# Layer-norm roots by a power on GpSimd instead of a Newton iteration on VectorE, with the norms applied three blocks sooner

## The chip, the cores and the metric

One core of a Trainium2 chip runs one decoder layer. The metric is the time of one execution in microseconds (us) on the device. The engines are named as in the profile: PE (TensorE, the matmuls), ACT (ScalarE), DVE (VectorE), POOL (GpSimd) and SP, which here only issues transfers. The kernel before takes 452.65 us, the median of three executions (452.16 to 453.39).

## What is computed

```python
x = _layernorm(x + attention(x))          # 1024 rows, 128 columns, 16 heads of 8
x = _layernorm(x + gelu(x @ ctx.T) * (x @ ctx.T) @ ctx)   # ctx: 6404 rows, 128 columns
x = _layernorm(x + experts(x))            # 8 experts, the best 2 of 8 weighted per row

def _layernorm(x, eps=1e-05):
    return (x - mean(x)) / sqrt(var(x) + eps)
```

The rows are worked on in two halves of 512, so each of the three norms is taken twice: six norms in all. A half is four tiles of 128 rows; a norm therefore needs only 128x4 inverse square roots.

## The kernel before, in words

Every engine has its own list of instructions, written out by hand in `build`, and semaphores order them between engines. There is no scheduler: what stands ahead on an engine runs first.

The work has these stages. First the attention of both halves, in 64 steps (up to about 206 us in the trace). Then the crossing: 102 blocks, numbered k (51 for each half of the rows; 50 blocks of 128 context rows and one of 4). Then 16 passes over the experts (8 for each half), and a tail in which the last norm is finished and written out.

A block k of the crossing goes over four engines:

- PE computes three matmuls of 512 columns into a bank (lines 929 to 931, `cross`), which need `hid` of block k-3 to be done, and then three matmuls that add block k-4 to the result (lines 942 to 944, `cross_sum`), which need `hid_lo` of block k-4.
- ACT applies the gelu to the bank (line 666), and rounds `hid` of block k-1 (line 650, `hid_hi`).
- DVE multiplies gelu and bank (line 1304, `hid`). In odd blocks it also subtracts for block k-1 (line 1290, `hid_lo` of the even blocks).
- POOL does the same subtraction for the odd blocks (line 550), after ACT has rounded that block, which is during block k+1 of DVE. It has nothing else to do in this stage.

Other work is threaded into the blocks at fixed numbers. Every fifth block from 14 to 69, PE turns a piece of the experts' weights (line 957), ACT copies it, and up to block 50 DVE subtracts for it a block later (line 1297). The attention norm of the second half (the first crossing stretch, 224 to 240 us) is taken in blocks 12 to 22, with `PROJ[1]` = 9, and the crossing norm of the first half (the second stretch, 296 to 310 us) in blocks 58 to 69, with `ACC` = 55. After it comes the routing of that half to the experts (310 to 346 us, blocks 72 to 86): many small operations on DVE and one exponential on ACT.

One norm on DVE is `norm_stats` (4 BN_STATS, 4 BN_AGGR), `norm_start` (2 operations: add eps, first guess by an integer operation), `norm_newton` three times (3 operations each) and `norm_apply` (4 TENSOR_SCALAR of 128x128, line 1167). All 11 root operations work on 128x4, each waiting for the one ahead of it. In the crossing they are spread: `norm_start` in block 5, one round in each of blocks 6 to 8, and `norm_apply` in block 9 after `PROJ[1]` or `ACC`. PE turns the normed rows (line 706, `rows_to_T`) three blocks after `norm_apply`, between `cross` and `cross_sum` of that block, and everything behind it on PE waits with it.

The other four norms are: the attention norm of the first half, inside the attention steps; the crossing norm of the second half and the last norm of the first half, inside the experts; and the last norm of the second half, in the tail.

Of the kernel before, what the change touches and what calls it, by code (L numbers as in the profile page):

```python
# [49 lines left out]
XJ = FB + 1  # L50
XA = 2 * XJ
WARM_UP = 2
NEWTON = 3
LAG = 4
WT_CHUNKS = NE + NE // 2

# [39 lines left out]
def builds_by_pool(b):  # L96

    return b - 1
# [79 lines left out]
def build(nc, x, ctx, qkv_w, qkv_b, proj_w, proj_b, gate_w, w13, w2, out):  # L178
# [10 lines left out]
    with stack:  # L189
        def sb(name, shape, dt, scope=stack):  # L190
            return scope.enter_context(nc.sbuf_tensor(name, shape, dt))
# [13 lines left out]
        norm_s = sb("norm_s", [P, 4, HB], f32)  # L205
# [178 lines left out]
        down_taken = sem("down_taken")  # L384
        last_sum = sem("last_sum")
        normed = sem("normed")
        stored = sem("stored")

        block = stack.enter_context(nc.Block())
# [33 lines left out]
        def _(pool):  # L423
# [16 lines left out]
            nc.gpsimd.tensor_copy(ident_r[:, :], ident[:, :]).then_inc(constants_set, 1)  # L440
            nc.gpsimd.memset(v_strip[:, :, :, D + 1:VS], 0.0).then_inc(constants_set, 1)
            nc.gpsimd.memset(v_strip[:, :, :, D:D + 1], 1.0).then_inc(constants_set, 1)
            for mask, n in ((lt4, 4), (lt8, NE)):
                link(nc.gpsimd.memset(mask[:, :, :], 1.0))
                nc.gpsimd.affine_select(out=mask[:, :, :], in_=mask[:, :, :], compare_op=ALU.is_ge, fill=0.0, base=-1,
                                        pattern=[[1, n], [-1, n]], channel_multiplier=0).then_inc(masks_made, 1)

            def part_stack(b):

                w, g, th = build_of(b)  # L450
                pool.wait_ge(score_done, build_tile(b) + 1)
                if b == 2:
                    pool.wait_ge(rows_marked, 1)
                link(nc.gpsimd.tensor_scalar(high_p[:, :], full[:, b % FULLS, :], low_rows_of[:, w:w + 1], 1.0,
                                             ALU.mult, ALU.mult))
                nc.gpsimd.tensor_tensor((q_st, k_st)[w][:, g, halves[th]], full[:, b % FULLS, :], high_p[:, :].bitcast(f32),
                                        ALU.subtract).then_inc(built_p, 1)
                pool.wait_ge(built_p, builds_by_pool(b))

            def bias_values(n):  # L460

# [80 lines left out]
            for c in range(7, CTX_CHUNKS):  # L542
                split_rows(c)
            split_max(7)

            for k in range(XA):
                if k % 2 == 1:
                    rows = FR if k % XJ == FB else P
                    pool.wait_ge(xa_high, k + 1)
                    nc.gpsimd.tensor_tensor(hid_lo[0:rows, k % 4, :], hid[0:rows, k % 3, :],  # L550
                                            hid_hi[0:rows, k % 4, :].bitcast(f32), ALU.subtract).then_inc(xa_low[1], 1)

        @block.scalar
        def _(sc):
# [106 lines left out]
            for k in range(XA):  # L661
                rows = FR if k % XJ == FB else P
                sc.wait_ge(xa_ready, k + 1)
                if k >= 2:
                    sc.wait_ge(xa_hid, k - 1)
                nc.scalar.activation(gelu[0:rows, k % 2, :], cross_bank(k)[0:rows, :], ACT.Gelu_apprx_tanh).then_inc(xa_gelu, 1)  # L666
                if k == 1:
                    take_pv(UNITS - 1)
                if k:
                    high(k - 1)  # L670
                w = weight_chunk_at(k)
                if w is not None:
                    sc.wait_ge(wt_ready, w + 1)
                    dst, at = (w13_T_hi, w) if w < NE else (w2_T, w - NE)
                    nc.scalar.copy(dst[:, 512 * at:512 * (at + 1)], weight_bank).then_inc(wt_taken, 1)
                if k == ACC:
                    take_acc(0)
                if k == ACC + 17:
                    router_exp(0)
            high(XA - 1)  # L680
            take_acc(1)
# [10 lines left out]
        def _(pe):  # L692
# [284 lines left out]
            for k in range(XA + LAG):  # L977
                if k < XA:
                    cross(k)
                if k == 0:  # L980
                    weighted_sums(STEPS - 1, 0)
                    weighted_sums(STEPS - 1, 1)
                if k == PROJ[1] - 3:
                    attend_rows(UNITS - 1)
                if k == LAG:
                    pe.wait_ge(pv_taken, UNITS)
                if k == PROJ[1]:
                    attended_T(1)
                if k == PROJ[1] + 3:
                    project(1)  # L990
                if k == PROJ[1] + 12:
                    rows_to_T(1, 2)
                    x1_jobs.append(jobs[0])
                w = weight_chunk_at(k)
                if w is not None:
                    weight_transposes(w)
                if k == ACC + 3:
                    crossed_rows(0)
                if k == ACC + 12:
                    rows_to_T(0, 3)  # L1000
                if k == ACC + 17:
                    router_logits(0)
                if k >= LAG:
                    cross_sum(k - LAG)
# [50 lines left out]
        @block.vector  # L1055
        def _(ve):
            V = nc.vector
            links, jobs = [0], [0]

            def link(ins):  # L1060

# [75 lines left out]
            def norm_stats(th):  # L1137
# [3 lines left out]
                link(last)  # L1141
                for b in range(HB):
                    last = V.bn_aggr(mean_var[:, b, :], stats[:, b, :])
                link(last)

            def norm_start():

                var, r = norm_s[:, 0, :], norm_s[:, 1, :]
                link(V.tensor_scalar(var, mean_var[:, :, 1], EPS, None, ALU.add))
                link(V.tensor_scalar(r.bitcast(i32), var.bitcast(i32), -0.5, float(0x5F3759DF), ALU.mult, ALU.add))  # L1150

            def norm_newton():

                var, r, t, t2 = (norm_s[:, i, :] for i in range(4))
                link(V.scalar_tensor_tensor(out=t, in0=r, scalar=-0.5, in1=r, op0=ALU.mult, op1=ALU.mult))
                link(V.tensor_tensor(t2, t, var, ALU.mult))
                link(V.scalar_tensor_tensor(out=r, in0=t2, scalar=1.5, in1=r, op0=ALU.add, op1=ALU.mult))

            def norm_root():
                norm_start()  # L1160
                for _ in range(NEWTON):
                    norm_newton()

            def norm_apply(th):
                for b in range(HB):
                    tb = HB * th + b
                    last = V.tensor_scalar(x_rows[:, tb, :], pre_norm[:, tb, :], mean_var[:, b, 0:1], norm_s[:, 1, b:b + 1],
# [23 lines left out]
            for n in range(STEPS):  # L1191
# [5 lines left out]
                if n == PROJ[0] + 1:  # L1197
                    add_projected(0)
                    norm_stats(0)
                if n == PROJ[0] + 3:  # L1200
                    norm_root()
                if n == PROJ[0] + 4:
                    norm_apply(0)
                if n == PROJ[0] + 6:
# [94 lines left out]
            for k in range(XA):  # L1299
# [16 lines left out]
                    add_projected(1)  # L1316
                if k == PROJ[1] + 4:
                    norm_stats(1)
                if k == PROJ[1] + 5:
                    norm_start()  # L1320
                if k in range(PROJ[1] + 6, PROJ[1] + 6 + NEWTON):
                    norm_newton()
# [4 lines left out]
                if k == PROJ[1] + 13:  # L1327
# [6 lines left out]
                if k == ACC + 5:  # L1334
                    norm_start()
                if k in range(ACC + 6, ACC + 6 + NEWTON):
                    norm_newton()
                if k == ACC + 9:
                    norm_apply(0)
                if k == ACC + 12:  # L1340
                    take_x2(0)
                if k == ACC + 13:
                    high_x2(0)
                if k == ACC + 14:
                    low_x2(0)
# [6 lines left out]
                if k == ACC + 24:  # L1352
                    mask_groups()
                if k == ACC + 26:
                    beats(masked, NE)
                if k == ACC + 28:
                    ties(lt8[:, :, :], NE)
                if k == ACC + 30:
                    rank(rank8, NE)
                if k == ACC + 31:  # L1360
                    route_experts(0)

            def hidden(u):
# [21 lines left out]
            for m in range(2 * NE):  # L1385
# [4 lines left out]
                    norm_stats(1)  # L1390
                if m:
                    add_expert(m - 1)
                if m == 1:
                    norm_root()
                if m == 2:
                    norm_apply(1)
                if m == 3:
# [17 lines left out]
                if m == NE + 2:  # L1415
                    norm_root()
                if m == NE + 3:
                    norm_apply(0)

# [13 lines left out]
            norm_root()  # L1433
            norm_apply(1)


# [20 lines left out]
```

## Time and profile before

| | |
|---|---|
| median of three executions | 452.65 us |
| the profiled execution | 451.91 us, of which its span is 450.2 us |
| PE busy | 429.6 us (95%) |
| DVE busy | 355.5 us (79%) |
| ACT busy | 313.7 us (70%) |
| POOL busy | 155.2 us (34%) |
| granted TensorE clock, mean | 0.994 |
| chain that ended last | PE 75%, DVE 15%, ACT 5%, issue 4%, POOL 1% |

The span runs from the first to the last instruction; the 1.7 us around it are start and end of the execution. The busy share of PE is high in all stages, so a shorter time has to come from the few places where PE waits, or from the tail, where PE has finished.

### The profile page before, as it was taken

What the parts mean: (1) busy time and instruction counts of PE and PEld (TensorE: products, weight loads), DVE (VectorE), ACT (ScalarE), POOL (GpSimd) and SP (SyncE); (2) the same over time, 40 slices, a digit from 0 to 9 for tenths busy, and PEclk for the clock granted to TensorE, in tenths of its full rate; (3) what the DMA queues carried; (4) which work ended last, traced back from release to release, by engine and by line L of the source; (5) the groups of instructions that cost most, each with busy time, mean ns of one, the idle gap of its engine ahead of it and who ended that gap; (6) DMA issues with size and microseconds to landing.
All of it is one profiled execution on the core that took longest, in us unless ns stands there. A gap on an engine that the chain in (4) does not pass through costs nothing.

```text
span 450.2 us, 7833 instructions
## 1 busy us (share of the span) xinstructions
PE 429.6 (95%) x2915; PEld 277.0 (62%) x2915; DVE 355.5 (79%) x625; ACT 313.7 (70%) x571; POOL 155.2 (34%) x168
## 2 busy tenths in 40 slices
PE   8899999999999999999999999999989999999992
PEld 6453444444434344435877887787866868988882
DVE  5998887888999999245799777789799748678756
ACT  3638988888989898889668878877966852332220
POOL 5736035522683554002433444343433520000000
PEclk9999999999999999999999999999999999999997
DMA  7300000000000000003300300000000000000000
GB/s 271 102 1 0 3 2 1 1 1 2 0 1 1 1 2 1 1 1 95 95 0 0 95 1 1 1 0 2 1 0 1 0 0 3 1 0 1 24 1 23
DMA packets 6862, 8.37 MB, mean 19 GB/s; under 512 B 1572, under 2 KB 5160, under 8 KB 6824
## 3 DMA queue, kind: packets, MB, share of 16 engines
q1 hardware_dynamic: 6264, 7.61, 5.3%
q8 instruction: 23, 0.38, 0.4%
q10 hardware_dynamic: 560, 0.26, 0.2%
q14 instruction: 15, 0.12, 0.1%
HBM read 7.35 MB, written 0.52 MB: 17 GB/s over the span
## 4 chain that ended last, share of the span: by engine, by line
PE 75%; DVE 15%; ACT 5%; issue 4%; POOL 1%; POOLq 0%; DVEq 0%; ACTq 0%
PE psum L848 15%; PE psum L834 13%; PE psum L1031 6%; DVE hid L1304 4%; PE psum L929 3%; PE psum L1016 3%; PE psum L1018 3%; PE psum L1017 3%; PE psum L930 3%; PE psum L942 3%; PE psum L931 3%; PE psum L943 3%; PE psum L944 3%; DVE neg_max L1110 3%; PE psum L749 2%
## 5 line engine op out<-in xcount | busy, mean ns | idle before, releaser
L1110 DVE TENSOR_REDUCE neg_max<-psum 128x2 f32<-128x1024 f32 x128 | 149.2, 1220 | 16.4 <-PE psum L803 15.5
L636 ACT ACTIVATE probs<-psum 128x512 f32<-128x512 f32 x256 | 135.1, 597 | 18.1 <-PE psum L834 15.5
L550 POOL TENSOR_TENSOR hid_lo<-hid,hid_hi 128x512 fp32r<-128x512 f32 (+1 forms) x51 | 66.4, 1302 | 117.5 <-ACT hid_hi L650 117.5
L1304 DVE TENSOR_TENSOR hid<-gelu,psum 128x512 f32<-128x512 f32 (+1 forms) x102 | 69.4, 685 | 29.4 <-ACT gelu L666 25.0
L848 PE MATMUL psum<-probs,v_strip 128*32 128x256 f32 x1024 | 81.6, 391 | 2.1 <-ACT o_T L628 1.4
L650 ACT CAST hid_hi<-hid 128x512 fp32r<-128x512 f32 (+1 forms) x102 | 62.8, 616 | 17.1 <-DVE hid L1304 16.2
L666 ACT ACTIVATE gelu<-psum 128x512 f32<-128x512 f32 (+1 forms) x102 | 61.1, 599 | 18.2 <-PE psum L931 17.6
L834 PE MATMUL psum<-q_st,k_st 32*128 32x512 f32 x256 | 72.9, 495 | 0.4 <-ACT full L581 0.4
L834 PEld LDWEIGHTS psum<-q_st,k_st 32*128 32x128 f32 x256 | 32.2, 181 | 51.6 <-ACT probs L636 25.1
L803 PE MATMUL psum<-k_st,q_st 32*128 32x512 f32 x232 | 57.2, 494 | 0.7 <-DVE q_st L1100 0.5
L687 ACT ACTIVATE silu<-psum 128x512 f32<-128x512 f32 x32 | 19.0, 598 | 48.0 <-PE psum L1018 48.0
L942 PE MATMUL psum<-hid_hi,ctx_hi 128*128 128x512 f32 (+1 forms) x102 | 42.3, 415 | 0.6 <-POOL hid_lo L550 0.4
L848 PEld LDWEIGHTS psum<-probs,v_strip 128*32 128x32 f32 x1024 | 20.2, 108 | 35.5 <-issue 17.9
L944 PE MATMUL psum<-hid_lo,ctx_hi 128*128 128x512 f32 (+1 forms) x102 | 40.4, 396 | 0.0
L943 PE MATMUL psum<-hid_hi,ctx_lo 128*128 128x512 f32 x100 | 39.6, 396 | 0.0
L1290 DVE TENSOR_TENSOR hid_lo<-hid,hid_hi 128x512 fp32r<-128x512 f32 (+1 forms) x51 | 35.3, 692 | 0.9 <-ACT hid_hi L650 0.3
L1031 PEld LDWEIGHTS psum<-w_T,act 128*128 128x128 f32 x256 | 30.9, 192 | 1.4
L1031 PE MATMUL psum<-w_T,act 128*128 128x128 f32 x256 | 31.0, 275 | 0.0
L1369 DVE TENSOR_TENSOR act<-silu,psum 128x512 f32<-128x512 f32 x32 | 21.3, 686 | 11.2 <-ACT silu L687 6.7
L1016 PE MATMUL psum<-x_T_hi,w_T_hi 128*128 128x512 f32 x64 | 26.7, 418 | 0.0
L1018 PE MATMUL psum<-x_T_hi,w_T_lo 128*128 128x512 f32 x64 | 25.3, 395 | 0.0
L1017 PE MATMUL psum<-x_T_lo,w_T_hi 128*128 128x512 f32 x64 | 25.2, 395 | 0.0
(163 smaller groups left out, 651.4 us busy)
## 6 DMA issues: line engine op xcount, KB each, us to landing
ctx_rows<-in_ctx SPq DMA_DIRECT2D x5, 640.0 KB, 8.9
w_rows<-in_L_ffn_w_weight SPq DMA_DIRECT2D x1, 1024.0 KB, 5.8
x_rows<-in_x SPq DMA_DIRECT2D x2, 256.0 KB, 4.2
out<-x_rows SPq DMA_DIRECT2D x2, 256.0 KB, 2.3
wqkv<-in_L_attn_qkv_w ACTq DMA_DIRECT2D x1, 192.0 KB, 3.5
bias_v<-in_L_attn_qkv_b ACTq DMA_DIRECT2D x1, 64.0 KB, 7.1
wproj<-in_L_attn_proj_w SPq DMA_DIRECT2D x1, 64.0 KB, 9.5
bias_p<-in_L_attn_proj_b SPq DMA_DIRECT2D x1, 64.0 KB, 9.8
```

The lines of the kernel that those rows point to most:

```text
L550: nc.gpsimd.tensor_tensor(hid_lo[0:rows, k % 4, :], hid[0:rows, k % 3, :], hid_hi[0:rows, k % 4, :].bitcast(f32), ALU.subtract).then_inc(x ...
L636: nc.scalar.activation(probs[:, n % 2, hh, :], bank, ACT.Exp, scale=SCALE).then_inc(score_done, 1)
L650: nc.scalar.copy(hid_hi[0:rows, k % 4, :], hid[0:rows, k % 3, :]).then_inc(xa_high, 1)
L666: nc.scalar.activation(gelu[0:rows, k % 2, :], cross_bank(k)[0:rows, :], ACT.Gelu_apprx_tanh).then_inc(xa_gelu, 1)
L803: last = mm(slot[:, halves[n]], q_st[rows, g, at:at + P], k_st[rows, g, halves[kh]], start=True, stop=True)
L834: mm(bank, k_st[rows, g, P * kb:P * (kb + 1)], q_st[rows, g, halves[half]], start=True, stop=True).then_inc(score_ready, 1)
L848: last = mm(pv_bank[VW * hh:VW * hh + VS, cols], v_strip[:, kb, GH * g + hh, :], probs[:, n % 2, hh, cols], start=(kb == 0 and part == 0), ...
L942: mm(acc_banks[th], hi, hid_hi[0:rows, k % 4, :], start=(j == 0), stop=False)
L944: mm(acc_banks[th], hi, hid_lo[0:rows, k % 4, :], start=False, stop=(j == FB)).then_inc(xa_summed, 1)
L1031: last = mm(rows, act[:, 2 * (m % 2) + ib, P * b:P * (b + 1)], w2_T[:, (2 * e + ib) * C:(2 * e + ib + 1) * C], start=(ib == 0), stop=(ib = ...
L1110: V.tensor_reduce(neg_max[:, u, kh, b, 2 * p:2 * (p + 1)], slot.rearrange("p (h k) -> p h k", h=2), axis=AX.X, op=ALU.max, negate=True).th ...
L1304: V.tensor_tensor(hid[0:rows, k % 3, :], gelu[0:rows, k % 2, :], cross_bank(k)[0:rows, :], ALU.mult).then_inc(xa_hid, 1)
```

## The change

The root moves to POOL: `x + eps` by a TENSOR_SCALAR and a power of -0.5 by a TENSOR_TENSOR, both on 128x4, with a semaphore from DVE (`spread_known`) and one back (`root_made`). `norm_start`, `norm_newton` and `norm_root` go. In the crossing the steps after the root come three blocks sooner: `norm_apply`, `rows_to_T` on PE, the rounding of the turned rows, and for the first half the whole routing, with its exponential on ACT and its logits on PE. POOL makes the six roots at fixed places of its list: after its last work for the attention, after the odd blocks 13 and 59 (the `if` stands in the even blocks 14 and 60), and three at the end.

```diff
+            link(nc.gpsimd.memset(minus_half[:, :], -0.5))
...
+            def root(n):
+
+                pool.wait_ge(spread_known, n + 1)
+                link(nc.gpsimd.tensor_scalar(norm_s[:, 0, :], mean_var[:, :, 1], EPS, 1.0, ALU.add, ALU.mult))
+                nc.gpsimd.tensor_tensor(norm_s[:, 1, :], norm_s[:, 0, :], minus_half[:, :], ALU.pow).then_inc(root_made, 1)
...
             split_max(7)
+            root(0)
...
+                if k == PROJ[1] + 5:
+                    root(1)
+                if k == ACC + 5:
+                    root(2)
+            for n in range(3, 6):
+                root(n)
...
-                if k == ACC + 17:
+                if k == ACC + 14:
                     router_exp(0)
...
-                if k == PROJ[1] + 12:
+                if k == PROJ[1] + 9:
                     rows_to_T(1, 2)
...
-                if k == ACC + 12:
+                if k == ACC + 9:
                     rows_to_T(0, 3)
-                if k == ACC + 17:
+                if k == ACC + 14:
                     router_logits(0)
...
-                link(last)
...
+                last.then_inc(spread_known, 1)
 
             def norm_apply(th):
+                norms[0] += 1
+                ve.wait_ge(root_made, norms[0])
...
-                if k == PROJ[1] + 5:
-                    norm_start()
-                if k in range(PROJ[1] + 6, PROJ[1] + 6 + NEWTON):
-                    norm_newton()
+                if k == PROJ[1] + 6:
+                    norm_apply(1)
                 if k == PROJ[1] + 9:
-                    norm_apply(1)
-                if k == PROJ[1] + 12:
                     slot = high_x1(1)
...
-                if k == ACC + 17:
-                    route_shift()
-                if k == ACC + 20:
                     route_softmax(0)
-                if k == ACC + 22:
+                if k == ACC + 19:
                     route_groups()
...
-            link(last)
-            norm_root()
+            last.then_inc(spread_known, 1)
             norm_apply(1)
```

The list of DVE around the attention norm of the second half, from the first Newton round of block 15 on (`norm_s` holds the roots, `x_rows` the normed rows), is before:

```order
L1156 TENSOR_TENSOR norm_s<-norm_s 128x4
L1157 SCALAR_TENSOR_TENSOR norm_s<-norm_s 128x4
L1304 TENSOR_TENSOR hid<-gelu,psum 128x512
L1155 SCALAR_TENSOR_TENSOR norm_s<-norm_s 128x4
L1156 TENSOR_TENSOR norm_s<-norm_s 128x4
L1157 SCALAR_TENSOR_TENSOR norm_s<-norm_s 128x4
L1304 TENSOR_TENSOR hid<-gelu,psum 128x512
L1290 TENSOR_TENSOR hid_lo<-hid,hid_hi 128x512
```

The same place now, from the statistics in block 13 on:

```order
L1156 BN_STATS stats<-pre_norm 128x6 x4
L1159 BN_AGGR mean_var<-stats 128x2 x4
L1302 TENSOR_TENSOR hid<-gelu,psum 128x512 x2
L1288 TENSOR_TENSOR hid_lo<-hid,hid_hi 128x512
L1295 TENSOR_TENSOR w_T_lo<-psum,w_T_hi 128x512
L1167 TENSOR_SCALAR x_rows<-pre_norm,mean_var,norm_s 128x128 x4
L1302 TENSOR_TENSOR hid<-gelu,psum 128x512 x2
L1288 TENSOR_TENSOR hid_lo<-hid,hid_hi 128x512
```

The 11 root operations are gone from DVE, and the norm is applied in block 15, behind a `hid_lo` and a weight subtraction, where before it stood in block 18 behind a `hid` alone.

POOL's list, from the end of its work for the attention on (`m_pad` is its last step there), is now:

```order
L484 CAST m_pad<-neg_max 128x16
L485 TENSOR_TENSOR m_pad<-neg_max,m_pad 128x16
L466 TENSOR_SCALAR norm_s<-mean_var 128x4
L467 TENSOR_TENSOR norm_s<-norm_s,minus_half 128x4
L560 TENSOR_TENSOR hid_lo<-hid,hid_hi 128x512 x7
L466 TENSOR_SCALAR norm_s<-mean_var 128x4
L467 TENSOR_TENSOR norm_s<-norm_s,minus_half 128x4
L560 TENSOR_TENSOR hid_lo<-hid,hid_hi 128x512 x23
```

Before, the 51 `hid_lo` followed `m_pad` without a break; now the second root stands between the `hid_lo` of blocks 13 and 15, and the third between those of blocks 59 and 61.

The routing on DVE, at the softmax over the experts' scores (`small`, `router`), was before:

```order
L1304 TENSOR_TENSOR hid<-gelu,psum 128x512 x2
L1290 TENSOR_TENSOR hid_lo<-hid,hid_hi 128x512
L1260 TENSOR_REDUCE small<-router 128x4
L1261 RECIPROCAL small<-small 128x4
L1262 TENSOR_TENSOR router<-router,small 128x32
L1304 TENSOR_TENSOR hid<-gelu,psum 128x512 x2
L1290 TENSOR_TENSOR hid_lo<-hid,hid_hi 128x512
```

and is now:

```order
L1288 TENSOR_TENSOR hid_lo<-hid,hid_hi 128x512
L1302 TENSOR_TENSOR hid<-gelu,psum 128x512
L1258 TENSOR_REDUCE small<-router 128x4
L1259 RECIPROCAL small<-small 128x4
L1260 TENSOR_TENSOR router<-router,small 128x32
L1302 TENSOR_TENSOR hid<-gelu,psum 128x512
L1288 TENSOR_TENSOR hid_lo<-hid,hid_hi 128x512
```

Three blocks are an odd number, so the step moves from behind DVE's `hid_lo` (an odd block) to behind a `hid` alone (an even block). The same happens to the four routing steps after it.

## Rows read from the trace of the kernel before

**Rows 1.** Busy time by stretch: us, then PE, PEld, DVE, ACT, POOL (instructions), clock, DMA.
```profile
224.00:240.00 16.00, 15.17 (x70) 11.54 (x69) 14.49 (x38) 10.61 (x20) 5.49 (x5) 1.00 0.00 0
...
296.00:310.00 14.00, 13.09 (x62) 10.13 (x61) 13.01 (x34) 9.90 (x18) 4.39 (x4) 1.00 0.00 0
310.00:346.00 36.00, 33.47 (x147) 25.87 (x146) 32.32 (x61) 26.66 (x49) 14.59 (x11) 1.00 0.01 2
...
366.00:441.00 75.00, 75.00 (x460) 65.67 (x459) 52.98 (x166) 23.70 (x37) 0.00 (x0) 1.00 0.02 5
```

**Rows 2.** PE in order of time, first crossing stretch: start us, us, engine, line, operation.
```profile
230.05 0.40 PE L929 MATMUL psum<-x1a_T_hi,ctx_T_hi 128*128 128x512 f32 x1
...
231.45 0.40 PE L929 MATMUL psum<-x1a_T_hi,ctx_T_hi 128*128 128x512 f32 x1
...
234.02 0.60 PE L957 MATMUL psum<-ident,w_rows_a 128*128 128x128 f32 x4
...
234.37 0.47 PE L942 MATMUL psum<-hid_hi,ctx_hi 128*128 128x512 f32 x1
...
238.29 0.63 PE L706 MATMUL psum<-ident,x_rows 128*128 128x128 f32 x4
```

**Rows 3.** PE in order of time, second crossing stretch.
```profile
302.40 0.40 PE L929 MATMUL psum<-x1b_T_hi,ctx_T_hi 128*128 128x512 f32 x1
...
309.06 0.63 PE L706 MATMUL psum<-ident,x_rows 128*128 128x128 f32 x4
```

**Rows 4.** DVE in order of time, first crossing stretch.
```profile
230.32 0.69 DVE L1297 TENSOR_TENSOR w_T_lo<-psum,w_T_hi 128x512 fp32r<-128x512 f32 x1
230.93 1.11 DVE L1155 SCALAR_TENSOR_TENSOR norm_s<-norm_s 128x4 f32<-128x4 f32 x1
...
237.03 1.11 DVE L1167 TENSOR_SCALAR x_rows<-pre_norm,mean_var,norm_s 128x128 f32<-128x128 f32 x4
```

**Rows 5.** POOL in order of time, first crossing stretch (blocks 13 and 15).
```profile
227.49 1.29 POOL L550 TENSOR_TENSOR hid_lo<-hid,hid_hi 128x512 fp32r<-128x512 f32 x1 [2.40 <-ACT hid_hi L650]
230.73 1.29 POOL L550 TENSOR_TENSOR hid_lo<-hid,hid_hi 128x512 fp32r<-128x512 f32 x1 [1.95 <-ACT hid_hi L650]
```

**Rows 6.** ACT in order of time: rounding of blocks 14 and 15.
```profile
228.83 0.62 ACT L650 CAST hid_hi<-hid 128x512 fp32r<-128x512 f32 x1
...
230.04 0.61 ACT L650 CAST hid_hi<-hid 128x512 fp32r<-128x512 f32 x1
```

**Rows 7.** POOL and DVE in order of time, second crossing stretch.
```profile
298.88 1.30 POOL L550 TENSOR_TENSOR hid_lo<-hid,hid_hi 128x512 fp32r<-128x512 f32 x1 [2.39 <-ACT hid_hi L650]
...
299.67 0.54 DVE L1149 TENSOR_SCALAR norm_s<-mean_var 128x4 f32<-128x4 f32 x1
```

**Rows 8.** DVE groups by form, 310 to 346 us: busy us, mean ns | idle.
```profile
L1249 DVE TENSOR_TENSOR pair<-pair 128x256 f32<-128x256 f32 x1 | 1.6, 1556 | 0.0
...
L1243 DVE TENSOR_TENSOR pair<-router 128x256 f32<-128x256 f32 x1 | 0.4, 418 | 0.0
```

**Rows 9.** DVE hands a small result to POOL, in order of time.
```profile
180.67 0.18 DVE L1120 TENSOR_TENSOR neg_max<-neg_max 128x16 f32<-128x16 f32 x1
...
180.91 0.21 POOL L475 CAST m_pad<-neg_max 128x16 fp32r<-128x16 f32 x1 [6.81 <-DVE neg_max L1120]
181.20 0.23 POOL L476 TENSOR_TENSOR m_pad<-neg_max,m_pad 128x16 fp32r<-128x16 f32 x1
```

**Rows 10.** The tail on DVE in order of time.
```profile
443.73 0.38 DVE L1431 BATCH_NORM_AGGREGATE mean_var<-stats 128x2 f32<-128x6 f32 x4
444.14 0.17 DVE L1149 TENSOR_SCALAR norm_s<-mean_var 128x4 f32<-128x4 f32 x1
...
446.33 1.11 DVE L1167 TENSOR_SCALAR x_rows<-pre_norm,mean_var,norm_s 128x128 f32<-128x128 f32 x4
```

**Rows 11.** The attention norm of the first half: DVE, and PE that uses it.
```profile
194.07 1.12 DVE L1167 TENSOR_SCALAR x_rows<-pre_norm,mean_var,norm_s 128x128 f32<-128x128 f32 x4
...
199.94 0.66 PE L706 MATMUL psum<-ident,x_rows 128*128 128x128 f32 x4
```

More of the change, by code:

```diff
@@ L52 @@
 WARM_UP = 2
-NEWTON = 3
 LAG = 4
@@ L204, in build @@
         mean_var = sb("mean_var", [P, HB, 2], f32)
-        norm_s = sb("norm_s", [P, 4, HB], f32)
+        norm_s = sb("norm_s", [P, 2, HB], f32)
+        minus_half = sb("minus_half", [P, HB], f32)
         whole = ExitStack()
@@ L386, in build @@
         normed = sem("normed")
+        spread_known = sem("spread_known")
+        root_made = sem("root_made")
         stored = sem("stored")
@@ L1057, in _ @@
             V = nc.vector
-            links, jobs = [0], [0]
+            links, jobs, norms = [0], [0], [0]
             def link(ins):
@@ L1143, in norm_stats @@
                     last = V.bn_aggr(mean_var[:, b, :], stats[:, b, :])
-                link(last)
[L1146 to L1159, printed above, removed]
-                norm_start()
-                for _ in range(NEWTON):
-                    norm_newton()
+                last.then_inc(spread_known, 1)
             def norm_apply(th):
+                norms[0] += 1
+                ve.wait_ge(root_made, norms[0])
                 for b in range(HB):
@@ L1199, in _ @@
                     norm_stats(0)
-                if n == PROJ[0] + 3:
-                    norm_root()
                 if n == PROJ[0] + 4:
@@ L1318, in _ @@
                     norm_stats(1)
-                if k == PROJ[1] + 5:
-                    norm_start()
-                if k in range(PROJ[1] + 6, PROJ[1] + 6 + NEWTON):
-                    norm_newton()
+                if k == PROJ[1] + 6:
+                    norm_apply(1)
                 if k == PROJ[1] + 9:
-                    norm_apply(1)
-                if k == PROJ[1] + 12:
                     slot = high_x1(1)
-                if k == PROJ[1] + 13:
+                if k == PROJ[1] + 10:
                     low_x1(1, slot)
@@ L1333, in _ @@
                     norm_stats(0)
[L1334 to L1337, printed above, removed]
+                if k == ACC + 6:
+                    norm_apply(0)
                 if k == ACC + 9:
-                    norm_apply(0)
-                if k == ACC + 12:
                     take_x2(0)
-                if k == ACC + 13:
+                if k == ACC + 10:
                     high_x2(0)
+                if k == ACC + 11:
+                    low_x2(0)
                 if k == ACC + 14:
-                    low_x2(0)
+                    route_shift()
                 if k == ACC + 17:
-                    route_shift()
-                if k == ACC + 20:
                     route_softmax(0)
-                if k == ACC + 22:
+                if k == ACC + 19:
                     route_groups()
-                if k == ACC + 24:
+                if k == ACC + 21:
                     mask_groups()
-                if k == ACC + 26:
+                if k == ACC + 23:
                     beats(masked, NE)
+                if k == ACC + 25:
+                    ties(lt8[:, :, :], NE)
+                if k == ACC + 27:
+                    rank(rank8, NE)
                 if k == ACC + 28:
[L1357 to L1360, printed above, removed]
                     route_experts(0)
@@ L1392, in _ @@
                     add_expert(m - 1)
-                if m == 1:
-                    norm_root()
                 if m == 2:
@@ L1414, in _ @@
                     norm_stats(0)
-                if m == NE + 2:
-                    norm_root()
                 if m == NE + 3:
```

1 line of the change is left out of this document (removed).

## The prediction

> **What bounds the kernel now.** I read the busy times by stretch first. With the experts PE is busy 75.00 us of 75.00; in the two crossing stretches with a norm 0.83 and 0.91 us are missing, and in the routing stretch 2.53 us [rows 1]. In the chain of waits these three stretches, and the tail, are where DVE stands in place of PE. So the question is what each of them loses, and to which DVE operations.
>
> In the first crossing stretch, blocks 17 and 18 start 1.40 us apart on PE (230.05, 231.45), so three matmuls take 0.70 us [rows 2]. The `cross` of block 18 has thus issued by 232.15, and the turning of the normed rows starts at 238.29. Between them stand six triples (6 x 0.70 = 4.20) and one set of weight transposes (234.02 to 234.37, with the slower matmul behind it 0.44): 4.64 us of work in 6.14. **PE loses 1.50 us** there. In the second stretch the `cross` of block 64 starts at 302.40 and has issued by 303.10, the turning starts at 309.06 [rows 3], and the same 4.64 us stand between: **1.32 us are lost**.
>
> The cause is visible on DVE. A root operation of four columns took 1.11 us, from 230.93 to 232.04 [rows 4]; POOL's `hid_lo` of block 15 ran from 230.73 to 232.02 [rows 5]. In the second stretch an add of eps at 299.67 took 0.54 us, to 300.21, and POOL's `hid_lo` of block 59 ended at 300.18 [rows 7]. DVE waited for POOL's instruction each time, though no semaphore stood between them. The Trainium skill, "SBUF — State Buffer", section "Who interferes with whom", names this: VectorE's second port pair is shared with GpSimd, as an exclusive lock for a whole instruction, taken by a VectorE instruction with two SBUF inputs or in a two-port mode. These rows agree.
>
> **The tail.** The statistics end at 444.11 (443.73 + 0.38), and the norm is applied from 446.33 [rows 10]: 2.22 us for 11 operations, all on the path to the end. Now two hand-overs and two POOL operations stand there. DVE's small result ended at 180.85 and POOL started at 180.91, so 0.06 for a hand-over; a POOL operation on 16 columns took 0.21 and 0.23, with 0.08 for the linked wait between [rows 9]. The one price that the trace lacks is **P, the power**. It isn't below 0.23, the two-input POOL operation on 16 columns [rows 9]; the same kind on 512 columns took 1.29 [rows 5], and I take that as the other end, since four columns leave room there for over a hundred times the arithmetic of a subtraction. A power is several operations per column, but only on four columns, so I stay near the small row and double it: P = 0.45. The path is 0.06 + 0.23 + 0.08 + 0.45 + 0.06 = 0.88: **gain 1.34** (1.56 with P = 0.23, 0.49 with 1.29).
>
> **First crossing stretch.** The DVE time that goes is more than the 1.50 us that PE can get back, so I follow block 15. POOL ends block 13 at 228.78 [rows 5]; the statistics are done before that. The add takes it to 229.03, the power runs from 229.11 to 229.56. DVE has no root operations in block 14 now, so its `hid_lo` of block 14 waits for ACT's rounding, which ends at 229.45 [rows 6], and then for the power until 229.56: 0.09 us. It and the weight subtraction take 0.60 each (230.32 to 230.93 [rows 4]), so the norm could be applied from 230.76. ACT's rounding of block 15 isn't earlier than now, since PE sets it; POOL starts that `hid_lo` at 230.73 [rows 5]. That is a tie within 0.03 us. `norm_apply` is a TENSOR_SCALAR with one SBUF input, as the add of eps that waited in [rows 7], so I let it wait for POOL to 232.02; it ends 1.11 us later at 233.13 [rows 4], and PE turns the rows 0.15 later, as now (238.14 to 238.29 [rows 2, 4]): 233.28. PE was ready at 232.15, loses 1.13 in place of 1.50, and nothing behind it is late: **gain 0.37**. If DVE wins the tie the norm ends at 231.87 and PE loses nothing: 1.50.
>
> **Second crossing stretch.** POOL ends block 59 at 300.18 [rows 7], the add ends at 300.41. No weight subtraction stands on DVE here. Its `hid_lo` of block 60 starts at about 300.43, and the power, due at 300.49, waits for it to about 301.10, then runs to 301.55. The norm is applied from 301.61. POOL's `hid_lo` of block 61 is due two blocks after that of block 59, at 298.88 + 2.80 = 301.68. This time DVE is ahead by 0.07; the norm ends at 302.72, PE is ready at 303.10: **gain 1.32**. If POOL wins, the norm starts at 302.98, ends at 304.09, PE turns at 304.24, a loss of 1.14: gain 0.18.
>
> **Routing.** Nothing is removed here, but seven of the eight steps move from odd blocks, behind DVE's `hid_lo`, to even ones, where POOL's `hid_lo` starts just as DVE is done with `hid`. The exponential with its table loads on ACT moves in front of the rounding of an odd block, whose `hid_lo` is POOL's, so that one comes late to PE. Today such waits are there too: one operation took 1556 ns where another of its shape took 418 [rows 8]. By parity alone I can't say which placing is better. At best the 2.53 us that PE misses [rows 1] shrink by some 1.5; at worst one more wait of 1.14 (1556 - 418) reaches PE. I take **0**.
>
> **What costs nothing.** The first norm has slack: it is applied by 195.19 and PE uses it at 199.94 [rows 11], 4.75 us later. The roots inside the experts are behind a PE that is full [rows 1]. The constant -0.5 is set before POOL's first wait for ACT. Behind the second root on POOL waits the `hid_lo` of block 15, which PE needs four blocks later; a root of under 1.5 us is done before that is due.
>
> **Sum.** 1.34 + 0.37 + 1.32 + 0 = 3.03, so 448.9 us for the profiled execution of 451.91. It lies 0.74 under the median of 452.65; from the median the forecast is **449.6 us**.
>
> **Rivals.**
>
> *The lock takes both stretches.* POOL also wins in the second stretch (0.18), and routing loses 1.14: 1.34 + 0.37 + 0.18 - 1.14 = 0.75, so 451.9. For it: both leads are under 0.1 us, and four TENSOR_SCALARs in a row give POOL gaps to enter. The rule of the Trainium skill ("SBUF — State Buffer", section "Who interferes with whom") says just this: whichever starts first holds the pair for its whole instruction, so a root on POOL is itself one more holder.
>
> *The lock takes neither*, or the four operations of the norm don't need it: 1.56 + 1.50 + 1.32 + some of routing's 1.5 = 4.4 to 5.9, so 446.8 to 448.3. For it: no row shows this form of TENSOR_SCALAR beside POOL work.
>
> *The power is slow*, the one that ends slower. The tail gains 1.79 - P. In the first stretch P stands in front of DVE's `hid_lo`, and all behind it is late by P - 0.36, then waits for POOL: gain about 1.2 - P; in the second likewise about 0.9 - P. The sum 3.9 - 3P turns at P = 1.3, the upper row. At P = 3 it is -5.1: 457.8. For it: no row has a power; against: four columns only. The Trainium skill, "GPSIMD Engine Reference", section "Instruction dispatch", has a first call of freshly loaded code pay about 6 us once. If that holds for this power, the first root pays it, and its slack of 4.75 and the 2.2 us of the old root would nearly hide it; no run here shows it.
>
> *It doesn't do what it says* only if POOL reached a root late; it waits for DVE in all six places, except behind blocks 13 and 59, which is in the sums.
>
> **Chances.** Forecast 0.45; lock in both 0.20; in neither 0.18; slow power 0.17. A change under 0.3% (1.36 us) can't be told from none in this kernel. The first and third are faster, of the second a third; the slow power splits into 0.04 near the turn and 0.13 slower. Faster 0.70, same 0.17, slower 0.13. The range reaches from the lock-free case with part of the routing's gain, 447.0, to the power at its upper row, 453.0.
>
> **What would show it.** In the profile after: the power's duration on POOL; the time from the last BN_AGGR to `norm_apply` in the tail (0.9 us); whether TENSOR_SCALAR on `x_rows` has a longest duration near 1.3 us, which is the lock; PE's missing time by stretch, near 0.4 and 0 in place of 0.83 and 0.91, and 2.5 in routing. The prediction is wrong if the power takes over 1 us, or if routing's missing time moves by more than 1.5 us.

## The result, and the profile after

The changed kernel takes **450.02 us** (median of 4 executions, 449.57 to 450.54) against 452.50 for the kernel before (452.16 to 453.39, on the same chip): a ratio of 0.9942, 95% interval 0.9925 to 0.9960, so 2.5 us or 0.55% faster. The forecast was 449.6, and faster. Its profiled execution took 450.1 us with a span of 448.4, the clock 0.994 as before.

Busy time by stretch, columns as in [rows 1]:

```profile
224.00:240.00 16.00, 15.50 (x74) 12.34 (x73) 14.65 (x31) 11.22 (x21) 7.74 (x7) 1.00 0.01 2
296.00:310.00 14.00, 13.55 (x64) 10.88 (x63) 12.35 (x27) 10.43 (x20) 6.94 (x7) 1.00 0.01 1
310.00:346.00 36.00, 34.10 (x148) 25.79 (x147) 31.63 (x60) 27.79 (x50) 14.32 (x11) 1.00 0.00 1
366.00:439.00 73.00, 73.00 (x448) 64.08 (x447) 48.73 (x140) 23.11 (x36) 2.41 (x4) 1.00 0.02 5
```

PE still misses 0.50 and 0.45 us in the two crossing stretches. Fixed windows mislead where the second trace is shifted, so I measure by the program: the start of `cross` for blocks 16, 30, 62, 69, 95 and 101 on PE, before and then after.

```profile
228.65 0.40 PE L929 MATMUL psum<-x1a_T_hi,ctx_T_hi 128*128 128x512 f32 x1
...
251.50 0.39 PE L929 MATMUL psum<-x1a_T_hi,ctx_T_hi 128*128 128x512 f32 x1
...
299.60 0.40 PE L929 MATMUL psum<-x1b_T_hi,ctx_T_hi 128*128 128x512 f32 x1
...
311.61 0.39 PE L929 MATMUL psum<-x1b_T_hi,ctx_T_hi 128*128 128x512 f32 x1
...
352.86 0.39 PE L929 MATMUL psum<-x1b_T_hi,ctx_T_hi 128*128 128x512 f32 x1
...
361.18 0.40 PE L929 MATMUL psum<-x1b_T_hi,ctx_T_hi 128*4 128x512 f32 x1
```

```profile
229.21 0.40 PE L945 MATMUL psum<-x1a_T_hi,ctx_T_hi 128*128 128x512 f32 x1
...
251.20 0.40 PE L945 MATMUL psum<-x1a_T_hi,ctx_T_hi 128*128 128x512 f32 x1
...
299.36 0.40 PE L945 MATMUL psum<-x1b_T_hi,ctx_T_hi 128*128 128x512 f32 x1
...
310.62 0.39 PE L945 MATMUL psum<-x1b_T_hi,ctx_T_hi 128*128 128x512 f32 x1
...
351.78 0.40 PE L945 MATMUL psum<-x1b_T_hi,ctx_T_hi 128*128 128x512 f32 x1
...
360.18 0.39 PE L945 MATMUL psum<-x1b_T_hi,ctx_T_hi 128*4 128x512 f32 x1
```

Blocks 16 to 30 (the first stretch) took 22.85 and now 21.99: 0.86 gained. Blocks 62 to 69 (the second): 12.01 and 11.26, 0.75 gained. Blocks 69 to 95 (routing): 41.25 and 41.16, 0.09. From block 101 to the end of the span (89.02 and 88.22): 0.80, the tail. **Together 2.50.** The span shrank by 1.8 only, since 0.56 were already lost at block 16 and 0.14 go elsewhere. The 0.56 are scatter from the first microseconds, before any norm: by 6.30 us PE is already 0.61 later than in the kernel before. A second profile of the same changed kernel (e9) reaches block 0 only 0.23 later, the first one 0.59. The medians, over several executions, differ by 2.48.

The tail after, all engines:

```profile
442.72 0.38 DVE L1417 BATCH_NORM_AGGREGATE mean_var<-stats 128x2 f32<-128x6 f32 x4
443.19 0.20 POOL L466 TENSOR_SCALAR norm_s<-mean_var 128x4 f32<-128x4 f32 x1 [27.88 <-DVE mean_var L1417]
443.46 1.01 POOL L467 TENSOR_TENSOR norm_s<-norm_s,minus_half 128x4 f32<-128x4 f32 x1
444.51 1.11 DVE L1167 TENSOR_SCALAR x_rows<-pre_norm,mean_var,norm_s 128x128 f32<-128x128 f32 x4 [1.41 <-POOL norm_s L467]
```

From the end of the statistics (443.10) to the norm are 1.41 us in place of 2.22 [rows 10]. The power is 1.01 of them.

The first crossing stretch after, on DVE, POOL and PE:

```profile
228.56 1.47 DVE L1302 TENSOR_TENSOR hid<-gelu,psum 128x512 f32<-128x512 f32 x2
229.95 0.68 DVE L1288 TENSOR_TENSOR hid_lo<-hid,hid_hi 128x512 fp32r<-128x512 f32 x1
230.55 0.69 DVE L1295 TENSOR_TENSOR w_T_lo<-psum,w_T_hi 128x512 fp32r<-128x512 f32 x1
231.15 2.08 DVE L1167 TENSOR_SCALAR x_rows<-pre_norm,mean_var,norm_s 128x128 f32<-128x128 f32 x4
```

```profile
229.72 1.01 POOL L467 TENSOR_TENSOR norm_s<-norm_s,minus_half 128x4 f32<-128x4 f32 x1
231.29 1.35 POOL L560 TENSOR_TENSOR hid_lo<-hid,hid_hi 128x512 fp32r<-128x512 f32 x1 [0.56 <-ACT hid_hi L666]
```

```profile
232.48 0.40 PE L947 MATMUL psum<-x1a_T_hi,ctx_T_lo 128*128 128x512 f32 x1
233.38 0.63 PE L722 MATMUL psum<-ident,x_rows 128*128 128x128 f32 x4 [0.50 <-DVE x_rows L1167]
```

DVE's `hid_lo` of block 14 ran from 229.95 to 230.63 in the middle of POOL's power (229.72 to 230.73) and took its usual 0.68: this power didn't keep DVE out. POOL's subtraction did. The norm took 2.08 in place of 1.11 [rows 4]. It began first, at 231.15, POOL's `hid_lo` of block 15 followed at 231.29, and the second of the four norm operations took 1320 ns. The line's instructions in 231 to 234 us (shortest, median and longest in ns):

```profile
L1167 DVE TENSOR_SCALAR x_rows<-pre_norm,mean_var,norm_s x4: 333/336/1320, 231.2 to 232.9; 128x128 f32<-128x128 f32 x4
```

PE's three matmuls of block 18 have issued by 232.71 (0.70 after their start at 232.01), the turning starts at 233.38: 0.67 lost where 1.50 were.

The second stretch, POOL, then ACT's rounding of block 61 and then DVE:

```profile
300.30 1.34 POOL L467 TENSOR_TENSOR norm_s<-norm_s,minus_half 128x4 f32<-128x4 f32 x1
301.62 1.29 POOL L560 TENSOR_TENSOR hid_lo<-hid,hid_hi 128x512 fp32r<-128x512 f32 x1
```

```profile
300.75 0.61 ACT L666 CAST hid_hi<-hid 128x512 fp32r<-128x512 f32 x1
```

```profile
300.10 0.68 DVE L1288 TENSOR_TENSOR hid_lo<-hid,hid_hi 128x512 fp32r<-128x512 f32 x1
301.68 2.08 DVE L1167 TENSOR_SCALAR x_rows<-pre_norm,mean_var,norm_s 128x128 f32<-128x128 f32 x4 [0.90 <-POOL norm_s L467]
```

Here the power began while DVE's `hid_lo` ran, and took 1.34. The norm could begin at 301.68, and POOL's next `hid_lo` was 0.06 ahead of it; of the four norm operations the first took 1312 ns. That `hid_lo` had its input from ACT at 301.36 and stood right behind the power in POOL's own list, so it began as the power ended (301.64), while the norm still had the hand-over to DVE before it.

The theory that the experiments led to, the **A** of e10 and of e5: POOL takes the roots off DVE, which gives back all that PE lost in both stretches; the earlier place of the norm then loses about half of it again, since the norm meets POOL's `hid_lo` just when PE wants it. It was not there from the start: the A of e2 and of e3 still had the norm lose about 0.7 in each stretch wherever it stands beside POOL's `hid_lo`, and both runs went against it. The rivals: all of the gain is the tail (B in the first run); the earlier place is the gain (B in the second); what is still lost is the wait for the root (C); DVE has too much work in that block anyway (D).

### The profile page after: what moved, and what is told of

Same layout as the page of the kernel before. It is cut to its first block, busy times and chain, and to the rows that moved or that the text cites. A ratio compares the mean times of both kernels' runs of the same rounds, so it can differ in the third digit from the quotient of the medians.

```text
span 448.4 us, 7776 instructions
## 1 busy us (share of the span) xinstructions
PE 430.1 (96%) x2915; PEld 277.6 (62%) x2915; DVE 342.9 (76%) x559; ACT 313.6 (70%) x571; POOL 162.7 (36%) x181
## 4 chain that ended last, share of the span: by engine, by line
PE 79%; DVE 11%; ACT 5%; issue 3%; POOL 1%; POOLq 0%; DVEq 0%; ACTq 0%
PE psum L864 15%; PE psum L850 13%; PE psum L1047 6%; PE psum L945 4%; PE psum L946 4%; PE psum L947 4%; PE psum L958 4%; PE psum L959 4%; PE psum L960 4%; PE psum L1032 3%; PE psum L1034 3%; PE psum L1033 3%; DVE neg_max L1126 3%; DVE hid L1302 2%; PE psum L765 2%
## 5 line engine op out<-in xcount | busy, mean ns | idle before, releaser
L466 POOL TENSOR_SCALAR norm_s<-mean_var 128x4 f32<-128x4 f32 x6 | 1.2, 195 | 85.8 <-DVE mean_var L1159 57.8
```

## The experiments

All twelve ran beside the kernel before; gains are in us against its profile, by the same starts of blocks as above.

| kernel | us (ratio to before, 95%) | first | second | routing | tail |
|---|---|---|---|---|---|
| changed, first profile | 450.02 (0.9925 to 0.9960) | 0.86 | 0.75 | 0.09 | 0.80 |
| e1, Newton in the tail | 450.92 (0.9945 to 0.9970) | 0.85 | 0.75 | 0.08 | 0.03 |
| e2, roots on POOL, old blocks | 448.77 (0.9900 to 0.9927) | 1.54 | 1.38 | -0.01 | 0.80 |
| e3, two blocks sooner | 448.96 (0.9904 to 0.9931) | 1.55 | 1.38 | -0.44 | 0.86 |
| e4, powers among the experts | 449.35 (one execution, no interval) | 0.90 | 0.68 | 0.23 | 0.75 |
| e5, norm ahead of POOL | 449.04 (0.9914 to 0.9941) | 1.55 | 1.39 | 0.24 | 0.81 |
| e6, Newton, three sooner | 453.83 (1.0029 to 1.0070) | -0.92 | -0.75 | 0.10 | -0.01 |
| e7, e2 with two powers | 449.42 (0.9926 to 0.9951) | 1.55 | 1.38 | -0.04 | -0.33 |
| e8, e2, tail in halves | 448.28 (0.9899 to 0.9926) | 1.54 | 1.38 | -0.04 | 1.51 |
| e9, changed again | 449.67 (0.9928 to 0.9954) | 0.87 | 0.75 | 0.17 | 0.76 |
| e10, e2 again | 448.53 (0.9903 to 0.9933) | 1.54 | 1.38 | -0.02 | 0.87 |
| e11, e5 and tail in halves | 447.69 (0.9880 to 0.9907) | 1.55 | 1.39 | 0.24 | 1.54 |
| e12, changed, two powers | 452.73 (0.9999 to 1.0015) | 0.19 | -0.31 | 0.08 | -0.28 |

The kernel before took 452.77 beside e1 to e4, 452.15 beside e5 to e8, 452.43 beside e9 to e12: across these groups, compare ratios or the columns of places. Each row of places is one profile. The changed kernel's own code in the routing stands in the first row, in e1, e4, e9 and e12, and gave 0.08 to 0.23 there, so a routing gain of this size can't be told from scatter.

**e1.** The eleven operations of the Newton iteration (`newton_tail`) back in the tail alone.

```diff
-            last.then_inc(spread_known, 1)
-            norm_apply(1)
+            link(last)
+            newton_tail()
...
```

> The changed kernel, with the Newton iteration back on DVE for the last norm alone. Theory A (the gain of 2.48 us has three places: the tail 0.81, the two crossing stretches 0.84 and 0.75): only the tail's part goes, 450.0 + 0.8 = 450.8, and the time from the last BN_AGGR to the norm is 2.2 again. Theory B (all that can be measured comes from the tail; the stretches' gain is lost again later): 452.5, the time before.

450.92: theory A. The tail is one part of the gain (0.77), and the stretches keep theirs to the end.

**e2.** The roots stay on POOL; norms, turnings and routing go back to their old blocks.

```diff
-                if k == PROJ[1] + 6:
+                if k == PROJ[1] + 9:
                     norm_apply(1)
...
-                if k == ACC + 6:
+                if k == ACC + 9:
                     norm_apply(0)
...
```

> The changed kernel, with the norms and all that follows them put back into the blocks where they stood before; only the roots are on POOL. Theory A (the stretches gain because DVE is rid of eleven small operations in blocks 14 to 17 and 60 to 63): each stretch still loses about 0.7 in place of 1.50 and 1.32, so 450.0, within 0.5. Theory B (they gain because the norm is applied three blocks sooner, in another block of the pair): the losses of before come back, 450.0 + 0.84 + 0.75 = 451.6.

448.77, faster than either theory said. The old blocks cost nothing; they give the stretches all of their 1.50 and 1.32 back. In its second stretch DVE shows why:

```profile
303.69 0.69 DVE L1302 TENSOR_TENSOR hid<-gelu,psum 128x512 f32<-128x512 f32 x1
304.30 2.10 DVE L1167 TENSOR_SCALAR x_rows<-pre_norm,mean_var,norm_s 128x128 f32<-128x128 f32 x4
306.32 0.68 DVE L1302 TENSOR_TENSOR hid<-gelu,psum 128x512 f32<-128x512 f32 x1
```

The norm met POOL's `hid_lo` here as well (2.10), but the root was long done and the turning wasn't due, so PE was full (9.00 us of 9.00 from 301 to 310).

**e3.** As e2, but one block later than the change in place of three.

```diff
-                if k == PROJ[1] + 6:
+                if k == PROJ[1] + 7:
                     norm_apply(1)
...
```

> The changed kernel, with the norms one block later than in it (two blocks sooner than before), so that the norm stands behind hid alone in blocks 16 and 62 and no longer behind the hid_lo of blocks 14 and 60, with the power long over. Theory A (what is still lost, 0.67 and 0.69, is DVE's time for the norm beside POOL's hid_lo of blocks 15 and 61): both losses stay within 0.3, 449.5 to 450.5. Theory C (it is the wait for the root): both shrink to 0.2 or less, 449.0. Routing moves by one block of the pair too and can move either by up to 1.

Both losses are gone (1.55 and 1.38), as C had said and A not; my working of A had kept the loss wherever the norm meets POOL. The norm met it here too:

```profile
231.26 1.70 DVE L1167 TENSOR_SCALAR x_rows<-pre_norm,mean_var,norm_s 128x128 f32<-128x128 f32 x4
```

It ended at 232.96, which is 4.24 after the start of block 16, hardly later than in the changed kernel (4.02), and PE wants it one block of 1.40 us later. So the meeting costs nothing where the norm isn't wanted yet; which of the two waits costs in the changed kernel this run can't say, since one block more hides both. Routing lost 0.44. The extra time falls in blocks 73 to 75, behind the exponential on ACT: from one start of `cross` to the next they last 1.67, 1.49 and 1.46 us, where an undisturbed block takes 1.40. Why there was not tested.

**e4.** Powers and subtractions of several widths on POOL while DVE routes the second half; their results go nowhere (`masks` is a constant of zeros and ones).

```diff
+            pool.wait_ge(exp_ready, 2)
+            for wide in (1, 4):
+                link(nc.gpsimd.tensor_tensor(probe[:, 0:wide], norm_s[:, 0, 0:wide], minus_half[:, 0:wide], ALU.pow))
+            for wide in (4, 16, 48):
+                link(nc.gpsimd.tensor_tensor(probe[:, 0:wide], masks[:, 0:wide], masks[:, 0:wide], ALU.pow))
...
```

> The changed kernel, with powers of 1, 4, 4, 16 and 48 columns and subtractions of 4 and 48 columns on POOL among the experts, where POOL is idle and DVE routes the second half with operations that read two SBUF tiles. If the power's 1.01 us for 4 columns is mostly a fixed start, 1 column takes 0.8 to 1.0 and 48 columns under 3 us; if it goes by the column, 1 column takes about 0.4 and 48 columns 10 us. If POOL keeps DVE out for the whole of a power, a routing operation that starts in one ends with it; if not, it takes as long as in the changed kernel. The time stays at 450.0, since PE is full there.

POOL groups by form:

```profile
L573 POOL TENSOR_TENSOR probe<-lt 128x48 f32<-128x48 f32 x1 | 8.0, 8000 | 0.1
L573 POOL TENSOR_TENSOR probe<-lt 128x16 f32<-128x16 f32 x1 | 2.9, 2896 | 0.1
L571 POOL TENSOR_TENSOR probe<-norm_s,minus_half 128x4 f32<-128x4 f32 x1 | 1.0, 1022 | 0.1
...
L571 POOL TENSOR_TENSOR probe<-norm_s,minus_half 128x1 f32<-128x1 f32 x1 | 0.5, 549 | 20.3 <-ACT router L685 20.3
L575 POOL TENSOR_TENSOR probe<-lt 128x48 f32<-128x48 f32 x1 | 0.3, 268 | 0.1
```

The one execution took 449.35 us. Neither case quite, but nearer the second: (8000 - 549) / 47 = 159 ns for a column and about 0.39 us to start. The subtraction of 48 columns took 268 ns. A column of a power is thus far dearer than one of a subtraction. The last power ran from 397.8 to 405.8, and DVE routed beside it:

```profile
402.64 0.42 DVE L1251 TENSOR_TENSOR pair<-router 128x256 f32<-128x256 f32 x1
...
403.42 0.42 DVE L1256 TENSOR_TENSOR pair<-pair,lt 128x256 f32<-128x256 f32 x1
```

That is what these operations take in the changed kernel with POOL idle (0.41 and 0.42). POOL didn't keep DVE out for the length of this power.

**e5.** The norm stays three blocks sooner, but POOL's `hid_lo` of blocks 15 and 61 comes after it.

```diff
                     pool.wait_ge(xa_high, k + 1)
+                    if k == PROJ[1] + 6:
+                        pool.wait_ge(normed, 2)
+                    if k == ACC + 6:
+                        pool.wait_ge(normed, 3)
```

> The changed kernel, in which POOL's hid_lo of blocks 15 and 61 waits until the norm has been applied, so that it can't stand beside the norm on DVE. Theory A (the 0.67 and 0.69 us still lost in the changed kernel are the norm waiting for POOL's hid_lo, which takes the shared ports first): the norm takes 1.11 after the power, both losses fall to about 0.1, 450.0 - 1.3 = 448.7. Theory D (DVE has too much to do in block 15 whatever POOL does, and a later hid_lo only adds to it): 450.0 or up to 450.7.

449.04 with 452.15 beside it, and both stretches whole (1.55 and 1.39): A. First DVE, then POOL, in the first stretch:

```profile
231.17 1.11 DVE L1171 TENSOR_SCALAR x_rows<-pre_norm,mean_var,norm_s 128x128 f32<-128x128 f32 x4
232.20 1.28 DVE L1306 TENSOR_TENSOR hid<-gelu,psum 128x512 f32<-128x512 f32 x2
```

```profile
232.43 1.29 POOL L564 TENSOR_TENSOR hid_lo<-hid,hid_hi 128x512 fp32r<-128x512 f32 x1 [1.68 <-DVE x_rows L1171]
234.61 1.29 POOL L564 TENSOR_TENSOR hid_lo<-hid,hid_hi 128x512 fp32r<-128x512 f32 x1 [0.90 <-ACT hid_hi L670]
```

The norm starts at the same place as in the changed kernel and takes 1.11. POOL's `hid_lo` is over a microsecond later and PE waits for nothing in either stretch. In the second the norm still waits 0.90 for the root, as in the changed kernel, and takes 1.11 (300.96); so the root alone costs nothing, and the two lost times were this meeting.

**e6.** The kernel before, with the whole root in one block and the norms three blocks sooner.

```diff
                 if k == PROJ[1] + 5:
-                    norm_start()
-                if k in range(PROJ[1] + 6, PROJ[1] + 6 + NEWTON):
-                    norm_newton()
-                if k == PROJ[1] + 9:
+                    norm_root()
+                if k == PROJ[1] + 6:
                     norm_apply(1)
...
```

> The kernel before, with the whole Newton iteration in one block (14 and 60) and the norms and what follows them three blocks sooner: the change's second half without its first. Theory A (the operations on DVE are what costs, and sooner leaves fewer blocks to spread them over): each stretch loses about 2.2 in place of 1.50 and 1.32, 452.5 + 1.6 = 454.1. Theory B (sooner is the gain): 452.5 - 1.6 = 450.9.

453.83, 0.3% to 0.7% slower than before: A. Sooner without POOL loses 0.92 and 0.75 more.

**e7.** e2 with the same power done twice, one behind the other, in every root.

```diff
+                link(nc.gpsimd.tensor_tensor(norm_s[:, 1, :], norm_s[:, 0, :], minus_half[:, :], ALU.pow))
                 nc.gpsimd.tensor_tensor(norm_s[:, 1, :], norm_s[:, 0, :], minus_half[:, :], ALU.pow).then_inc(root_made, 1)
```

> The kernel of e2_same_blocks with the power done twice in every root. Theory A (with the norm left in its old block three blocks hide the root in both stretches, so the power's length matters in the tail alone): 448.8 + 1.0 + 0.1 = 449.9. The rule of the prediction's third rival (each stretch pays the power too): 448.8 + 3.3 = 452.1.

A: the tail paid 1.13 (0.80 to -0.33), the stretches nothing.

**e8.** e2, with statistics, root and norm of the last half taken two tiles at a time.

```diff
                 last = V.bn_stats(stats[:, b, :], pre_norm[:, tb, :])
+                if b % 2:
+                    link(last)
+                    for done in (b - 1, b):
+                        last = V.bn_aggr(mean_var[:, done, :], stats[:, done, :])
+                    last.then_inc(spread_known, 1)
...
+            norm_apply(1, range(0, 2))
+            norm_apply(1, range(2, 4))
```

> The kernel of e2_same_blocks with the last norm in two halves: statistics, root and norm of blocks 0 and 1 run while the sums of blocks 2 and 3 are still made. With 0.55 us for one column and 1.02 for four, a power of two columns is about 0.71. Theory A (the power goes by the column and POOL runs beside DVE's sums): the last root ends 0.3 sooner and only two of the four norms follow it (0.55 in place of 1.11), so 0.8 to 0.9 less, 447.9. Theory E (a hand-over more costs as much as the shorter power saves): only the 0.55 of the norm, or less, 448.3 to 448.8.

By the trace 0.71 (1.51 against 0.80; 0.64 against e10's 0.87), between the two theories. The last root and norm:

```profile
442.82 0.70 POOL L467 TENSOR_TENSOR norm_s<-norm_s,minus_half 128x2 f32<-128x2 f32 x1
443.56 0.60 DVE L1169 TENSOR_SCALAR x_rows<-pre_norm,mean_var,norm_s 128x128 f32<-128x128 f32 x2 [0.61 <-POOL norm_s L467]
```

The ratios of e2 and e8 (0.9913 and 0.9912) don't show it; each is uncertain by about 0.15%, which is 0.7 us.

**e9, e10, e11.** The changed kernel, e2, and e5 with e8's tail, on one chip.

> The changed kernel as it is, on the same chip as the next two, so that they can be set against it and not only against the kernel before: 0.994 of the kernel before.

> The kernel of e2_same_blocks as it is. Theory A (the roots on POOL give 1.54 and 1.38 in the stretches, and the move by three blocks takes 0.7 and 0.6 of that away): 1.2 us under the changed kernel. Theory F (the 1.25 us between them were the scatter of two chips): within 0.4 of the changed kernel.

> The kernel of e5_norm_first (norms three blocks sooner, and POOL's hid_lo of blocks 15 and 61 behind them) with the last norm in two halves as in e8_tail_halves. If the parts add, 1.55 + 1.39 + 0.24 + 1.51 = 4.7 under the kernel before and 2.2 under the changed kernel; if the routing's 0.24 is chance, 4.4.

449.67 (449.58 to 450.43), 448.53 (448.27 to 449.53) and 447.69 (447.37 to 447.98), in that order. e10 is 1.14 under the changed kernel where 1.2 was worked out: A. e11 is 4.74 under the kernel before. Its interval, 4.2 to 5.4, holds both 4.7 and 4.4, but the columns add up to 4.72: the parts add. **By its median it is the fastest version, 0.9894 of the kernel before** (0.9880 to 0.9907).

**e12.** The changed kernel with every power twice (the edit of e7).

> The changed kernel with the power done twice in every root, so that a root is 1.09 longer. The rule of the prediction's third rival (every place pays the power in full, 3 us for each us of it): 450.0 + 3.3 = 453.3, slower than before. Theory A (the tail pays 1.1 in full; in the stretches the norm already waited up to 0.9 for POOL's hid_lo, and the longer root takes the place of a part of that wait): 451.3 to 453.0.

452.73, inside A's range and under the rule's 453.3; it is 3.06 over e9, at the upper end of A's 1.3 to 3.0. The places tell more: the tail paid 1.08, the first stretch 0.67, the second 1.06, together 2.81 for 1.09 us of power. So the second stretch paid in full, as the rule has it, and only the first took a part of the longer root into its wait. The kernel is now level with the kernel before (0.9999 to 1.0015).

## Why the prediction was right or wrong, point by point

*Direction and size.* Right: 2.48 us where 3.03 were forecast. That the sum came so near is in part luck: the tail gave 0.54 less than forecast and the second stretch 0.57 less, and the first stretch gave 0.49 more.

*P, the power.* **Mis-sized.** I chose 0.45 because four columns seemed near the small row; it is 1.01, nearer the upper bound of 1.29. By my own sign ("wrong if the power takes over 1 us") this step of the working failed, by 0.01 in the tail and by 0.34 in the second stretch, though the time lies in the range. The row was read wrongly: 16 columns of a subtraction in 0.23 [rows 9] say nothing of an operation that costs 0.159 us for each column (e4).

*The tail.* 0.80 in place of 1.34. The path is 0.09 + 0.20 + 0.07 + 1.01 + 0.04 = 1.41, and all but P is as forecast: the 0.56 by which P was too small is the whole difference.

*First stretch.* 0.86 in place of 0.37. "The `hid_lo` of block 14 waits for the power" is wrong; it ran beside it. And the tie with POOL's `hid_lo` had neither of my two outcomes: DVE began first and POOL still came in between its four operations. That it is this meeting that costs, is shown by e5.

*Second stretch.* 0.75 in place of 1.32. The step "DVE is ahead by 0.07" failed: the longer power, with 0.33 of wait for DVE's `hid_lo`, set the norm 0.06 behind POOL. I had POOL's `hid_lo` of block 61 start by ACT's time alone; a power that ends after that time has this `hid_lo` right behind it on POOL, ahead of DVE. The 1.32 were there to be had (e2, e3, e5).

*What removing Newton gives.* Here the working was short: I credited the first stretch with what the earlier place leaves, and never asked what the roots on POOL would give in the old place. e2 answers: all of it. The change's second half costs 1.14 us of what its first gains (e10 against e9), or 1.30 by the columns of the two stretches.

*Routing.* 0.09 and 0.17 where 0 was forecast. I miscounted the steps: six of the eight move from odd to even blocks, and the first and the last (`route_shift`, `route_experts`) from even to odd; behind the softmax five steps move as it does, not four. Single waits did move with them; the longest is 1203 ns after, 1556 before [rows 8]. One other placing lost 0.44 (e3), so the placing can matter by some tenths, which I couldn't have said from the rows; the 0.24 of e5 and e11 is no placing of its own, since the routing stands there as in the changed kernel. What makes e3's 0.44 stays open.

*The rivals.* The lock taking both stretches happened in part (0.68 of the first stretch's 1.54 and 0.63 of the second's 1.38 stayed lost), without routing's loss. The lock taking neither is refuted by the norm operations of 1320 and 1312 ns. The slow power has nearly the right slope (2.6 us for each us of power, e12, against 3), but the turn lies near P = 2.0, not 1.3: at P = 1.01 the tail gave what the rule says (0.80 against 0.78) and the two stretches 0.67 and 0.86 more. A likely reason, not tested by itself, is that the rule let the power and DVE's `hid_lo` shut each other out, and they ran side by side. The change did what it says; the sooner place was the part that didn't pay.

*The rules of the Trainium skill.* "SBUF — State Buffer", section "Who interferes with whom", in the Trainium skill has the holder of the shared ports keep them for its whole instruction. For POOL's subtraction the rows agree (1320 and 1312 ns beside it, 332 to 340 without). For POOL's power they don't: 8.0 us of it delayed no routing operation. That section also counts `tensor_scalar` among the operations that can take both port pairs, in a two-port mode; the norm, a TENSOR_SCALAR that reads one SBUF tile, did wait, and whether it ran in such a mode no run here shows. The first power of the program took 1.03 us and began 0.08 behind the add; the first call of about 6 us that "GPSIMD Engine Reference" in the Trainium skill, section "Instruction dispatch", has for freshly loaded code doesn't show there.

## What to carry to other kernels

Small operations that share an engine with the work PE waits for can be worth moving to an idle engine: eleven operations left DVE, and with the norm in its old block PE got back 2.9 us in two stretches (e2), even with every power done twice (e7). But leave the consumer where it was until the trace says otherwise: its old distance is what hides the moved operation and its meetings with others (e10 against e9, 1.14 us); one block more than in the change was enough for that in the two stretches (e3). If it must come sooner, put the other engine's long operation explicitly behind it (e5).

## What the runs showed of the hardware that I had not expected

- A power on POOL costs 0.39 us and 0.159 us for each column of 128 partitions (549 ns for 1, 1022 for 4, 2896 for 16, 8000 for 48), against 268 ns for a subtraction of 48.
- It delayed no DVE operation that ran beside it in these rows (0.68 for a subtraction of two SBUF tiles beside a power of 1.01, 0.42 beside one of 8.0), though it took 1.34 in place of 1.01 itself where it began during such a subtraction (300.30).
- A series of operations doesn't keep POOL out from its first to its last: POOL's `hid_lo`, 0.14 us behind the first of four norm operations, came in between them and cost the second 0.98 (1320 - 340).
